# Attention with experts in one program: picks loaded in unit 25, expert layer in three passes, transposes of the identity at the start

**Trace summary.** One profiled execution on the slowest core, in us unless ns is written; L12 is line 12 of the kernel. 1 busy time (PEld: TensorE's weight loads), 2 busy tenths in 40 slices (PEclk: granted clock), 3 DMA queues, 4 the chain that ended last, 5 costly groups with the idle time before them and its releaser, 6 DMA issues.

```text
span 375.4 us, 7503 instructions
## 1 busy us (share of the span) xinstructions
PE 356.0 (95%) x2532; PEld 264.3 (70%) x2532; DVE 311.8 (83%) x1038; ACT 266.0 (71%) x790; POOL 300.0 (80%) x299
## 2 busy tenths in 40 slices
PE   3878999999999999999999999999999999988995
PEld 2657777777777777777777777777777777644673
DVE  4766888988887888999999999999998889557983
ACT  2367777766677677777777777777777888656780
POOL 2299999888888899899999999999999999612441
PEclk9999999999999999999999999999999999999999
DMA  8200000001000000210000000300000000442001
GB/s 232 85 0 3 0 2 1 2 31 56 2 10 7 2 0 3 43 64 2 1 3 0 2 3 28 114 1 3 0 2 2 0 3 0 144 117 76 30 29 56
DMA packets 15177, 10.85 MB, mean 29 GB/s; under 512 B 4194, under 2 KB 12940, under 8 KB 15116
## 3 DMA queue, kind: packets, MB, share of 16 engines
q1 hardware_dynamic: 14564, 9.92, 9.2%
q10 hardware_dynamic: 576, 0.46, 0.4%
HBM read 6.84 MB, written 1.18 MB: 21 GB/s over the span
## 4 chain that ended last, share of the span: by engine, by line
PE 86%; DVE 4%; ACT 3%; SPq 3%; DMA 2%; issue 1%; ACTq 0%; DVEq 0%
PE s L878 19%; PE by L895 19%; PE pt L886 14%; PE bx L849 8%; PE bx L855 7%; PE by L864 6%; PE by L886 4%; SPq L290 3%; PE pt L1039 2%; PE pt L1045 2%; PE pt L1040 2%; DMA yT<-in_L_attn_w_kv_up_dram 1%; ACT PR L431 1%; PE bx L800 1%; PE bx L817 1%; DVE s L644 1%
## 5 line engine op out<-in xcount | busy, mean ns | idle before, releaser
L339 POOL TENSOR_SCALAR PR<-PR,rden 128x512 f32<-128x512 f32 (+3 forms) x256 | 273.6, 1090 | 24.1 <-DVE rden L656 24.1
L431 ACT ACTIVATE PR<-s,mn 128x512 f32<-128x512 f32 (+3 forms) x256 | 131.9, 527 | 57.9 <-DVE mn L644 57.9
L644 DVE CUSTOM_DVE_ANT_0 s<-s,pos_qk 128x512 f32<-128x512 f32 (+3 forms) x256 | 117.6, 522 | 1.2 <-PE s L878 1.0
L895 PE MATMUL by<-PT,VS 128*64 128x256 f32 (+3 forms) x512 | 76.0, 439 | 0.3 <-issue 0.3
L886 PE MATMUL pt<-ident,PR 128*128 128x128 f32 x512 | 66.5, 273 | 0.3 <-DVE PT L662 0.3
L886 PEld LDWEIGHTS pt<-ident,PR 128*128 128x128 f32 x512 | 59.5, 140 | 9.7 <-issue 1.1
L895 PEld LDWEIGHTS by<-PT,VS 128*64 128x64 f32 x512 | 34.3, 136 | 39.4 <-issue 33.2
L431 ACT ACTIVATION_READ_ACCUMULATOR PR<-s,mn 128x1 f32 x256 | 52.3, 204 | 0.0
L878 PE MATMUL s<-KH,QH 64*128 64x512 f32 (+3 forms) x256 | 47.0, 364 | 2.3 <-ACT KH L416 2.3
L440 ACT ACTIVATE PT<-pt 128x512 f32<-128x512 f32 (+2 forms) x96 | 40.5, 457 | 9.7 <-PE pt L886 9.7
L662 DVE COPY PT<-pt 128x512 f32<-128x512 f32 (+2 forms) x96 | 45.6, 503 | 1.2 <-PE pt L886 1.2
(11 more groups left out here) (176 smaller groups left out, 528.7 us busy)
## 6 DMA issues: line engine op xcount, KB each, us to landing
w_qk<-w_later SPq DMA_DIRECT2D x6, 256.0 KB, 2.3
PT<-picks_dram SPq DMA_DIRECT2D x24, 64.0 KB, 2.1
yT<-in_L_attn_x_dram SPq DMA_DIRECT2D x4, 256.0 KB, 4.7
PR<-in_L_attn_x_dram SPq DMA_DIRECT2D x4, 256.0 KB, 4.2
yT<-in_L_attn_w_kv_up_dram SPq DMA_DIRECT2D x2, 384.0 KB, 5.3
w_v<-w_later SPq DMA_DIRECT2D x3, 256.0 KB, 2.5
out_dram<-VS SPq DMA_DIRECT2D x3, 256.0 KB, 2.3
w_later<-in_L_attn_w_out_dram SPq DMA_DIRECT2D x1, 512.0 KB
```

Source lines behind the costliest of these rows:

```text
L339: last = nc.gpsimd.tensor_scalar(rows, rows, rden[i][:, col:col + 1], None, ALU.mult)
L431: last = nc.scalar.activation(PR[i][h][:, ROWS[j]:ROWS[j] + w], src[:, c0:c0 + w], ACT.Exp, scale=-1.0, bias=mn[i][:, col:col + 1], accum_ ...
L644: last = nc.vector.tensor_tensor_reduce(out=src[:, c0:c0 + w], in0=src[:, c0:c0 + w], in1=pos_qk[:, 512 - w:512], scale=1.0, scalar=3.0e38 ...
L895: last = mm(by[h * DH:(h + 1) * DH, j * P:T], VS[s][:, j, i * P + h * DH:i * P + (h + 1) * DH], PT[h][:, j, j * P:T], start=j == 0, stop=j ...
```

**Timings so far.**

| what | value |
|---|---|
| time, median of 3 runs | 377.11 us (376.52 to 377.49) |
| profiled execution | 377.1 us, span 375.4 us |
| busy: TensorE, VectorE, GpSimd, ScalarE | 356.0, 311.8, 300.0, 266.0 us |
| TensorE busy from 60 to 320 us | 259.30 of 260 us |
| GpSimd busy from 20 to 60 us | 40.00 of 40 us |
| granted clock, 10 to 20, 20 to 30, 30 to 40 us | 1.00, 0.83, 1.00 |
| DMA share, 0 to 10 us | 0.83 |
| a unit's first scores: at 15.91, at 36.19 us | 3.14, 1.79 us |
| VectorE busy, 345 to 350, 350 to 355, 355 to 360 us | 5.00, 5.00, 4.97 us |
| VectorE's low keys (line 634), mean of 32 | 691 ns |
| chain of waits, 330.84 to 341.36 us | loads of picks (line 290), one after the other |

**Task.**

```python
xn = layernorm(x)                                   # x: 4 x 512 x 128
latent = xn @ w_kv_down                             # 128 x 128
k, v = split(latent @ w_kv_up)                      # 16 heads of 64
q = xn @ w_q
att = softmax(causal(q @ k.T * 64 ** -0.5))
y = (att @ v) @ w_out
logits = xn @ Wg.T                                  # 8 experts
top1 = argmax(logits)
xhat = layernorm(xn)                                # the expert layer has its own
for e in range(8):                                  # hidden width 32
    h = gelu((xhat * ln_scale[e] + ln_bias[e]) @ W1[e] + b1[e])
    moe += (top1 == e) * (h @ W2[e] + b2[e])
return x + y + moe
```

**Modification.** The picks are loaded straight into the buffers in which they are multiplied, behind the loads for the last round of units (unit 25), all but one of the eight parts. The expert layer's first product goes in three passes over halves of weights and of xhat, into five banks instead of three; VectorE forms the low halves of xhat. The gelu writes back into its bank, and the multiplication reads it there. At the start, only the first quarter of x is loaded at once, the other three are issued by ScalarE after the weights; TensorE transposes the identity 10, 10, 5 and 4 times between its first steps, into a bank that is not yet in use; VectorE and ScalarE take some of their first steps in another order.

```diff
         xhat = sb("xhat", [P, NT, C])
-        xhatT = sb("xhatT", [P, TOK])
-        w1s = sb("w1s", [P, E, HID])
+        xhatT = sb("xhatT", [P, TOK], F32R)
+        xhatL = sb("xhatL", [P, TOK], F32R)
+        w1s = yT[:, 2, HD + 2 * E * HID:HD + 3 * E * HID].rearrange("p (e h) -> p e h", e=E)
+        w1_parts = sb("w1_parts", [P, 2, E * HID], F32R)
         w2_sb = sb("w2_sb", [P, G, C])
...
         by_expert = xhat[0:E, :, :].rearrange("e t c -> e (t c)")
-        chosen = [PR[1][1][:, 0:G * T].rearrange("p (g t) -> p g t", g=G), PT[0][:, 0:G, :], PT[0][:, G:2 * G, :],
-                  PT[1][:, 0:G, :]]
         logits_dram = nc.dram_tensor("logits_dram", [E, TOK], F32).ap()
...
-        gT = w_free[:, 0:G * TOK].rearrange("p (g t) -> p g t", g=G)
+        def gated(g, b):
+            c = T + (g * B + B - 1 - b) * T
+            return w_free[:, c:c + T]
...
-        p_xhatT, a_xhatT = sem("p_xhatT"), sem("a_xhatT")
+        p_xhatT, a_xhatT, v_xhatL = sem("p_xhatT"), sem("a_xhatT"), sem("v_xhatL")
+        a_w1, v_w1 = sem("a_w1"), sem("v_w1")
         p_hid, a_hid = sem("p_hid"), sem("a_hid")
...
             c = slice(b * T, (b + 1) * T)
-            return yT[:, r, c] if r < PAIRS else gT[:, r - PAIRS, c]
+            return yT[:, r, c] if r < PAIRS else gated(r - PAIRS, b)
...
         def _(sp):
-            for b in range(B):
-                sp.dma_start(x_sb[:, b * TT:(b + 1) * TT, :], x_v[:, b * TT:(b + 1) * TT, :]).then_inc(d_x[b], 16)
+            sp.dma_start(x_sb[:, 0:TT, :], x_v[:, 0:TT, :]).then_inc(d_x[0], 16)
             sp.dma_start(rows8[:, 0, :], wg).then_inc(d_small, 16)
...
             sp.dma_start(b1_rows[:], b1.rearrange("(g e) h -> g (e h)", g=G)).then_inc(d_small, 16)
+            sp.wait_ge(d_x[B - 1], 16)
             sp.dma_start(w1_sb, w1.rearrange("e d h -> d e h")).then_inc(d_small, 16)
...
+            def choices(b, g):
+                for p in range(E // G):
+                    e = g * (E // G) + p
+                    sp.dma_start(gated(g, b)[p * HID:(p + 1) * HID, :],
+                                 picks_dram[e:e + 1, b * T:(b + 1) * T].to_broadcast([HID, T])).then_inc(d_chosen[b], 16)
+            for b in range(B):
+                for g in range(G):
+                    if (b, g) != (B - 1, 0):
+                        choices(b, g)
             sp.wait_ge(s_t, 5 * (UNITS - 1))
                 sp.dma_start(x_again[b].rearrange("p (t c) -> p t c", c=C), x_v[:, b * TT:(b + 1) * TT, :]).then_inc(d_xa[b], 16)
-            for b in range(B):
-                if b == 0:
-                    sp.wait_ge(s_t, 5 * UNITS)
-                if b == 1:
-                    sp.wait_ge(s_y, UNITS)
-                for e in range(E):
-                    g, p = e // (E // G), e % (E // G) * HID
-                    sp.dma_start(chosen[b][p:p + HID, g, :],
-                                 picks_dram[e:e + 1, b * T:(b + 1) * T].to_broadcast([HID, T])).then_inc(d_chosen[b], 16)
+            sp.wait_ge(v_w, 1)
+            choices(B - 1, 0)
             for n, (b, t0, t1, _) in enumerate(PARTS):
...
                 pool.wait_ge(v_cols, 1)
-                for dst, a in ((w1s[:], 1), (w1b, 2)):
+                for dst, a in ((w1s, 1), (w1b, 2)):
                     nc.gpsimd.tensor_tensor(dst, w1_sb,
...
             act.dma_start(wq_raw[:, 0:2 * P], w_q[:, 0:2 * P]).then_inc(d_wq[0], 16)
+            for b in range(1, B):
+                act.dma_start(x_sb[:, b * TT:(b + 1) * TT, :], x_v[:, b * TT:(b + 1) * TT, :]).then_inc(d_x[b], 16)
             act.wait_ge(p_wdT, 1)
...
             def late(u):
+                if u == ROUND - 1:
+                    act.wait_ge(g_w1, 1)
+                    nc.scalar.activation(w1_parts[:, 0, :], w1s.rearrange("p e h -> p (e h)"), ACT.Copy).then_inc(a_w1, 1)
...
                         exps(u, k, 0, h)
-                    between(u)
                     if u < 2:
                         high_queries_of(u + 1, 1 - k % 2)
+                    between(u)
                     for h in range(2):
                         exps(u, k, 1, h)
+                    if u == 0:
+                        high_keys(u + 1, 1 - k % 2)
                 if more and u >= 2:
...
                     values(u + 1, (k + 1) % ROUND)
-                    high_keys(u + 1, 1 - k % 2)
+                    if u > 0:
+                        high_keys(u + 1, 1 - k % 2)
                 if turns:
...
             high_queries_of(0, 0)
+            high_keys(0, 0)
             rsqrt(1)
-            high_keys(0, 0)
             values(0, 0)
...
                 act.wait_ge(p_hid, n + 1)
-                nc.scalar.activation(gT[:, g, b * T:(b + 1) * T], hbank[n % 3][:], ACT.Gelu,
+                nc.scalar.activation(tb[n % 5][:], tb[n % 5][:], ACT.Gelu,
                                      bias=bias_h[:, g:g + 1]).then_inc(a_hid, 1)
...
+            def low_queries_of(u, i):
+                dve.wait_ge(a_q, u + 1)
+                nc.vector.tensor_tensor(QL[i][:], bx[:], QH[i][:].bitcast(F32), ALU.subtract).then_inc(v_q, 1)
+            def low_keys(u, i):
+                dve.wait_ge(a_k, u + 1)
+                nc.vector.tensor_tensor(KL[i][:], bx[:], KH[i][:].bitcast(F32), ALU.subtract).then_inc(v_k, 1)
             dve.wait_ge(d_x[0], 16)
...
             variance(0)
-            dve.wait_ge(d_x[1], 16)
-            statistics(0, x_sb, range(TT, 2 * TT))
             newton(0)
-            normal(0, xn, x_sb, range(TT)).then_inc(v_xn, 1)
-            dve.wait_ge(d_x[2], 16)
-            statistics(0, x_sb, range(2 * TT, 3 * TT))
+            for t in range(TT):
+                normal(0, xn, x_sb, (t,)).then_inc(v_xn, 1)
             low_queries(0)
             low_folded(0)
+            dve.wait_ge(d_x[1], 16)
+            statistics(0, x_sb, range(TT, 2 * TT))
+            low_queries_of(0, 0)
+            dve.wait_ge(d_x[2], 16)
+            statistics(0, x_sb, range(2 * TT, 3 * TT))
             dve.wait_ge(d_x[3], 16)
...
                 nc.vector.tensor_tensor(pick[:], pick[:], tops[1], ALU.is_ge).then_inc(v_pick, 1)
-            def low_queries_of(u, i):
-                dve.wait_ge(a_q, u + 1)
-                nc.vector.tensor_tensor(QL[i][:], bx[:], QH[i][:].bitcast(F32), ALU.subtract).then_inc(v_q, 1)
-            def low_keys(u, i):
-                dve.wait_ge(a_k, u + 1)
-                nc.vector.tensor_tensor(KL[i][:], bx[:], KH[i][:].bitcast(F32), ALU.subtract).then_inc(v_k, 1)
...
                     turned(u - 1, kp, 2)
+                    if u == UNITS:
+                        low_xhatT(3)
                     turned(u - 1, kp, 4)
+                if u == UNITS - 1:
+                    for n in range(3):
+                        low_xhatT(n)
...
+            def low_xhatT(n):
+                b = TURNED[n]
+                c = slice(b * T, (b + 1) * T)
+                dve.wait_ge(a_xhatT, n + 1)
+                nc.vector.tensor_tensor(xhatL[:, c], tb[b][:], xhatT[:, c].bitcast(F32), ALU.subtract).then_inc(v_xhatL, 1)
             def aside(u):
+                if u == ROUND - 1:
+                    dve.wait_ge(a_w1, 1)
+                    nc.vector.tensor_tensor(w1_parts[:, 1, :], w1s.rearrange("p e h -> p (e h)"),
+                                            w1_parts[:, 0, :].bitcast(F32), ALU.subtract).then_inc(v_w1, 1)
                 if u == UNITS - 1:
...
-            low_queries_of(0, 0)
+            low_keys(0, 0)
             ordered(last)
...
             dve.sem_inc(v_rn, 1)
-            low_keys(0, 0)
             dve.wait_ge(p_rows, 1)
...
                 dve.wait_ge(a_hid, n + 1)
-                c = gT[:, g, b * T:(b + 1) * T]
-                nc.vector.tensor_tensor(c, chosen[b][:, g, :], c, ALU.mult).then_inc(v_gm, 1)
+                nc.vector.tensor_tensor(gated(g, b), tb[n % 5][:], gated(g, b), ALU.mult).then_inc(v_gm, 1)
                 split_low(n + 4)
...
             mm = nc.tensor.matmul
+            def spin(n):
+                for m in range(n):
+                    nc.tensor.transpose(sbank[1][1][:, m % TT * P:(m % TT + 1) * P], ident[:], ident[:])
             pe.wait_ge(g_const, 1)
+            spin(10)
             pe.wait_ge(d_wd, 16)
             nc.tensor.transpose(by[:, 0:P], wd, ident[:]).then_inc(p_wdT, 1)
+            spin(10)
             pe.wait_ge(a_wdT, 1)
...
                 for j in range(TT):
+                    if b == 0:
+                        pe.wait_ge(v_xn, j + 1)
                     last = nc.tensor.transpose(tbank[b][:, j * P:(j + 1) * P], xn[:, b * TT + j, :], ident[:])
...
             fold(0)
-            pe.wait_ge(v_xn, 1)
             turn_inputs(0)
+            spin(5)
             pe.wait_ge(v_fold, 1)
...
             columns()
+            spin(4)
             for u in range(UNITS):
...
                 b, g = n // G, n % G
-                if n >= 3:
-                    pe.wait_ge(a_hid, n - 2)
```

(22 more changed lines are left out.)

**Forecast.** TensorE was taken as the bound from unit 2 to the last scores, with VectorE, ScalarE and GpSimd close behind. 3 us at the start and 3 us net at the end made 6 us: 371 us, range 367 to 375.

**After the run.** Faster: a run takes 0.63% less time than it did.

The changed kernel takes 374.38 us (median of 7 runs, 373.9 to 375.4) against 376.94 us of the kernel before beside it (376.32 to 377.49): a ratio of 0.9937, 95% interval 0.9923 to 0.995. That is 2.6 us less, well clear of noise, where 6 us were forecast. The profiled executions have spans of 375.4 and 372.6 us, so they differ by nearly the same.

The account below looks back on a forecast made before the run.

Parts of the forecast that it names:

- 3 us at the start: Start, up to unit 1: GpSimd's slack plus whatever the variances come earlier, taken as 3 us gained.
- 3 us at the end: End: early picks remove 3.2 us of TensorE idling; four VectorE subtractions of about 0.7 us are added; 3 us net.
- 1.5 us of slack: Start: estimated slack of 1.5 us in GpSimd's work on x and the first units' probabilities, which TensorE needs.
- the variances of x: Start: GpSimd waits for them until 16.11; reordered VectorE and ScalarE work makes them about 2 us earlier.
- the strongest case against it: Later variances cancel the start's gain, new subtractions hold last transposes about 1.5 us, low halves stay late: 378.5 us; slower 0.06.
- both ends: Whole kernel: the change acts at the start and the end, so only those were costed, 3 us each.
- The mechanism: End: TensorE idles 1.76, 0.72 and 0.72 us on VectorE's low halves behind late picks; loading seven units earlier removes this.
- lose little or nothing: End: expert products in three passes at about 0.23 us replace what the rows give 1.02 us.
- the next limit: End: VectorE's low halves, already almost solid from 345 to 360 us, become the next limit.

**Why the prediction was right in direction and wrong in size.**

The forecast added 3 us at the start and 3 us at the end. What came is 0.1 us at the start, 4.2 us at the end, and a loss of 1.4 us in the middle, where the forecast had no term. That 374.38 us still lies inside the stated range of 367 to 375 us is luck rather than merit, as two of these three parts were wrong.

**The main cause.** The kernel got 2.6 us faster (374.38 against 376.94 us, ratio 0.9937) because its end became 4.2 us shorter, of which the middle took back 1.4. Before, TensorE waited 3.57 us in the end for low halves on VectorE and GpSimd, behind the late loads of the picks (the experts' choice, a row for each expert); now it waits 0.80 us, and the eight expert products are cheaper. The gain hangs on the early loads of the picks: with these loads put back behind the last unit (the last of the 32 steps of attention), and everything else as changed, the kernel took 380.88 us, a ratio of 1.0083. That run keeps the new expert layer, whose later products then wait for the picks too; the early loads by themselves, in the old end, were not tried.

**The step that failed: the start, forecast as a gain of 3 us, gained nothing.** With the start of before put back (only the first batch of x still handed over tile by tile), the kernel took 374.27 us (0.9935). The reasoning had been that GpSimd's queue leaves 1.5 us of slack and that the variances of x, for which GpSimd waits, come about 2 us earlier by the new order on VectorE and ScalarE. The second half of it failed: the variances came 0.55 us later. TensorE's first keys were ready 2.5 us earlier (12.73 for 15.24; 13.36 without the added transposes), but GpSimd began at 16.66 us in place of 16.11, for VectorE now makes the first low keys ahead of the variances, 0.6 us, where it made them behind, and it was busy for 8.99 of the 10 us from 10 to 20. With the start put back, GpSimd began at 15.90. The prediction had named a start without gain as the strongest case against it, with the later loads of x as the cause; but VectorE's work on that x, from 10.24 us on, has no wait for a load ahead of it. VectorE's first minima stand behind the variances as well. The gain became a wait of 3.51 us for TensorE, its granted clock was 0.67 from 20 to 30 us (0.83 before), and the attention product of the first unit came at 38.39 against 38.50.

**What held the start was not one thing.** With batch 1 of x taken from GpSimd and given to VectorE, TensorE's transposes came 2 us earlier, and its next matmul waited 1.99 us for ScalarE: 374.19 us, no gain that can be measured. With the 3.51 us filled by more transposes of the identity, the first attention product came at 37.55 us, 0.84 us earlier, and then TensorE waited 0.37 and 0.71 us for GpSimd: 373.85 us, within the uncertainty of the changed kernel. This product was 0.95 us earlier than before the change, though GpSimd began 0.63 us later (16.74), so by these two executions the slack was about 1.6 us, and the forecast's 1.5 us was well estimated; it was used up by GpSimd's later start and by TensorE's lower clock. Without any transposes of the identity the kernel took 375.76 us. So those of the change do pay about 1.1 us here, but the new loads and order that came with them cost as much. What taking away VectorE's order, GpSimd's queue and the idle time together would give was not tried.

**A cost that was not in the sum.** The prediction said that the change acts at both ends, and priced nothing between. VectorE's low half of the first expert weights, 0.55 us of work in unit 7, lies there. It stood ahead of the low keys and waited 2.26 us for ScalarE's high half; TensorE lost 1.14 us in a wait and 1.41 us in all between two attention products. Made one unit later, the same work is free: 373.07 us, ratio 0.9897.

**The end, forecast at 3 us net, gave 4.2.** The mechanism was the one named: the late picks held VectorE's low halves back, and TensorE behind them. Ahead of the last attention product 1.40 us are lost: five expert products of three passes (0.69 us each, from the starts 0.23 us apart) stand there in place of three of about 0.87 by their starts, which is 0.8 us, and TensorE waits 0.38 us for a copy of probabilities behind VectorE's low halves of xhat, the input of the expert layer; the other 0.2 us are not accounted for. Behind it 5.61 us are won: TensorE's waits on VectorE and GpSimd for low halves fell from 3.57 to 0.80 us (2.8 us); three short expert products are left there in place of five long ones, 5 x 0.87 - 3 x 0.69 = 2.3 us; most of the rest lies behind the last block. Only the first was in the forecast as a gain. The expert products were to "lose little or nothing", which put at zero a term of its own numbers: it had three passes at 0.23 us for 1.02 us. By the starts the old product took 0.87 us, as the 1.02 us have a modelled end that overlaps the next matmul, so each became 0.18 us cheaper, and over eight of them it is 1.4 us. VectorE was the next limit as said (5.00 of 5 us busy in each stretch from 335 to 355), but TensorE no longer lost more than 0.8 us to it.

**What to carry to other kernels.**

A faster first engine pays only as far as the slowest chain behind it comes earlier too: before crediting a TensorE at its higher clock, follow when the engine that must answer it (here VectorE, which takes its work in the order of the program) gets to its answer. An operation of half a microsecond that waits for another engine belongs behind everything that the critical engine needs, or one step later, where its operand is long there. A load whose data has long been known should be issued as soon as its destination is free; when it is late, every engine that takes its work in order stands behind it.

**What the runs showed of the hardware.**

The same start, instruction for instruction, put the first unit's attention product at 38.39 us in one execution (of the changed kernel) and at 39.31 in another (of that with VectorE's low half of the expert weights one unit later). TensorE's times agree from 7.2 to 19.85 us. The difference behind that is the granted clock, 0.67 against 0.50 from 20 to 30 us: it was at 0.50, which is 1.2 GHz (the lower level), from 18 to 24 us and back at 1.00 from 26 to 28 in the first, and at 0.50 from 20 to 32 us in the second. TensorE had been idle for 3.5 us up to 19.85 us in both. The Trainium skill (TensorE: Matmul & The Clock Gate, "What's actually happening") says that the clock falls back when the engine idles, and that the moment of the turn differs from run to run of one kernel; these two executions agree.

The multiplication by the picks on VectorE read both operands from SBUF before. Its eight operations took 0.68 to 0.69 us, but for two, and these two are the ones that began while GpSimd was in an operation; each ends 0.54 to 0.55 us after that operation's end (start and duration, VectorE and GpSimd in the kernel before):

```profile
...
336.12 1.17 DVE L771 TENSOR_TENSOR w_later<-PT,w_later 128x512 f32<-128x512 f32 x1 [2.18 <-DMA PT<-picks_dram]
344.78 1.77 DVE L771 TENSOR_TENSOR w_later<-PT,w_later 128x512 f32<-128x512 f32 x1
...
335.47 1.27 POOL L368 TENSOR_TENSOR xl<-yT,xl 128x512 fp32r<-128x512 f32 x1 [7.41 <-ACT xl L459]
344.36 1.65 POOL L368 TENSOR_TENSOR KL<-yT,KH 128x512 fp32r<-128x512 f32 x1 [7.61 <-ACT KH L459]
...
```

In the changed kernel, where one operand comes from PSUM, the eight take 678 ns in the mean, but none of them began within an operation of GpSimd. That an operand from PSUM avoids the wait is seen in the low keys before, which have one: 0.69 us for each of the four made from 20 to 60 us, where GpSimd is busy without a gap. The Trainium skill (SBUF — State Buffer, "SBUF: two separate sides") says that VectorE with two SBUF inputs and GpSimd exclude each other at a shared port pair, which fits the long ones; no run here took GpSimd's work away to show it.

One load of picks of 64 KB as the profile counts it takes 0.46 us to issue on its queue (0.42 and 0.04 us of issue, in the chain of before from 330.84 to 341.36 us): the last 24 of the 32 late loads took 11 us to issue, so the last goes out long after the first.
